# Delaying three pieces of work: projections in a narrow cross attention, and a copy and an addition in self attention

## The edit

Narrow attention: the two halves of a key projection are issued after the chunks 12 and 18 instead of 9 and 15 and the first half of a value projection after 24 instead of 21; VectorE and ScalarE take them up three chunks later too. Self attention, both layers: ScalarE copies the output of the step two back before the first two exponentials of a step instead of after them. Differential self attention: GpSimd adds the second half of a pair four steps behind the widening instead of two.

```diff
--- before.py
+++ after.py
@@ -1218,13 +1218,13 @@
                         pe.wait_ge(masked, 1 + 2 * min(a + FIRST, N))
                         pe.wait_ge(v_ready, 1 + 2 * min(a + CG, N))
                         add_up(a - 1)
-                    if c == 9 and kb is not None:
+                    if c == 12 and kb is not None:
                         pe.wait_ge(o_ready, 1 + a)
                         project_keys(kb, 0, ps_p)
-                    if c == 15 and kb is not None:
+                    if c == 18 and kb is not None:
                         pe.wait_ge(masked, 1 + 2 * kb + 1)
                         project_keys(kb, 1, ps_p)
-                    if c == 21 and vb is not None:
+                    if c == 24 and vb is not None:
                         pe.wait_ge(o_ready, 1 + a)
                         pe.wait_ge(masked, 1 + 2 * min(a + FIRST + 1, N))
                         project_values(vb, 0, ps_p)
@@ -1279,11 +1279,11 @@
                 kb, vb = k_block(a), v_block(a)
                 for c in range(CH):
                     exponents(a, c)
-                    if c == 13 and kb is not None:
+                    if c == 16 and kb is not None:
                         take_high(kb, 0)
-                    if c == 19 and kb is not None:
+                    if c == 22 and kb is not None:
                         take_high(kb, 1)
-                    if c == 25 and vb is not None:
+                    if c == 28 and vb is not None:
                         take_values(vb, 0, ps_p)
                 if a + 1 < G:
                     take_maximum(a + 1)
@@ -1373,9 +1373,9 @@
                             take_maximum(a + 1, i)
                     if c == 6 and a:
                         divide(a - 1)
-                    if c == 11 and kb is not None:
+                    if c == 14 and kb is not None:
                         mask_keys(kb, 0, ps_p)
-                    if c == 17 and kb is not None:
+                    if c == 20 and kb is not None:
                         mask_keys(kb, 1, ps_p)
                 if a + 1 < G:
                     finish_maximum(a + 1)
@@ -1722,9 +1722,9 @@
             for e in range(0, 16, 2):
                 take_spread(e)
             for n in range(STEPS):
-                exponents(n, 0)
                 if n >= 2:
                     copy_out(n - 2)
+                exponents(n, 0)
                 exponents(n, 1)
             copy_out(STEPS - 2)
             copy_out(STEPS - 1)
@@ -1869,11 +1869,11 @@
             pool.wait_ge(const_in, 48)
             pool.tensor_copy(sel[:, :], sel_land[:, :]).then_inc(fixed, 1)
             pool.wait_ge(fixed, 5)
-            for n in range(STEPS + 2):
+            for n in range(STEPS + 4):
                 if n < STEPS:
                     spread_wide(n)
-                if diff and n >= 2 and n % 2:
-                    join(n - 2)
+                if diff and n >= 4 and n % 2:
+                    join(n - 4)
 
 
 LAMBDA_INIT = 0.8 - 0.6 * float(np.exp(-0.3 * 12))
```

## The computation

```python
def _L1_xattn_ref(queries, keys, values, valid_lens, Wq, Wk, Wv, Wo):
    q = split_heads(queries @ Wq)          # 4 x 16 heads x 256 x 16
    k = split_heads(keys @ Wk)             # 4 x 16 heads x 4096 x 16
    v = split_heads(values @ Wv)
    scores = jnp.einsum('bhqd,bhkd->bhqk', q, k) / jnp.sqrt(jnp.float32(hd))
    mask = jnp.arange(skv)[None, None, None, :] < valid_lens[:, None, None, None]
    scores = jnp.where(mask, scores, NEG)
    p_attn = jax.nn.softmax(scores, axis=-1)
    out = jnp.einsum('bhqk,bhkd->bhqd', p_attn, v)
    ...
    return out @ Wo

def _L1_attn_ref(...):                     # differential self attention, 16 pairs of heads
    attn1 = sdpa(q1, k1)                   # softmax(q1 k1^T * scale) @ v
    attn2 = sdpa(q2, k2)
    ...
    o = attn1 - lam * attn2
    ...
    return o @ W_proj + b_proj

# x of shape (4, 256, 256)
x = x + _L0_xattn_ref(_layernorm(x, axis=-1), ctx_1024, ...)
x = x + _L0_attn_ref(_layernorm(x, axis=-1), ...)      # plain self attention, 16 heads of 16
x = x + _L0_ffn_ref(_layernorm(x, axis=-1), ...)
x = x + _L1_xattn_ref(_layernorm(x, axis=-1), ctx_1024, ctx_1024, _lenS2, ...)
x = x + _L1_attn_ref(_layernorm(x, axis=-1), ...)
x = x + _L1_ffn_ref(_layernorm(x, axis=-1), ...)
```

## Baseline

| | |
|---|---|
| time, median of 3 (lowest, highest) | 4752.34 us (4751.19, 4753.76) |
| the profiled execution, time and span | 4754.62 us, 4752.7 us |
| busy: PE, DVE, ACT, POOL | 4166.2 (88%), 2741.3 (58%), 2186.9 (46%), 1537.8 (32%) us |
| steps of the narrow attention with projections, 3055 to 3775 us of the span | PE busy 686.83 of 720 us, DVE 494.99, ACT 407.90, granted clock 0.99 |
| steps of the narrow attention without, 3790 to 4100 us | PE busy 299.36 of 310 us, DVE 220.01, ACT 191.54, granted clock 1.00 |
| differential self attention, 4215 to 4400 us | PE busy 121.07 of 185 us, DVE 98.34, ACT 71.83, POOL 55.22, granted clock 0.77 |

### Its profile

The page is one execution under the profiler, slowest core; times in us unless marked ns, Lnnn a source line. Parts: engine busy times, 40 slices in busy tenths (PEclk is TensorE's granted clock), DMA queues, the critical chain, the costliest instruction groups (busy, mean ns, idle before and its releaser), DMA issues. The chain is left out here.

```text
span 4752.7 us, 77711 instructions
## 1 busy us (share of the span) xinstructions
PE 4166.2 (88%) x26758; PEld 2832.8 (60%) x26758; DVE 2741.3 (58%) x4163; ACT 2186.9 (46%) x3893; POOL 1537.8 (32%) x1213
## 2 busy tenths in 40 slices
PE   3799999999999999999977895899999999766499
PEld 1576766666766666766644794555555555333265
DVE  4566555555655556555536412566666677465566
ACT  2455655555555555555524211355555566333111
POOL 2355655555655555565502202200000000023000
PEclk8899999999999999999988897899999999877699
DMA  5744444444444434334220384744444322100011
GB/s 194 247 153 157 148 167 161 160 142 157 157 161 158 170 138 164 128 139 142 86 74 8 131 321 146 228 141 147 134 136 151 115 69 61 29 1 1 13 38 42
DMA packets 217082, 607.29 MB, mean 128 GB/s; under 512 B 43277, under 2 KB 128525, under 8 KB 162445
## 3 DMA queue, kind: packets, MB, share of 16 engines
q1 hardware_dynamic: 214048, 594.34, 37.2%
q0 software_dynamic: 2688, 8.39, 0.5%
HBM read 508.26 MB, written 94.37 MB: 127 GB/s over the span
## 5 line engine op out<-in xcount | busy, mean ns | idle before, releaser
L792 POOL TENSOR_TENSOR wa_acc<-wa_acc,wa_probs 128x512 f32<-128x512 f32 x930 | 1214.7, 1306 | 559.3 <-ACT wa_probs L623 507.1
L677 DVE TENSOR_REDUCE wa_mx<-wa_ps_m 128x2 f32<-128x1024 f32 x512 | 626.6, 1224 | 571.7 <-PE wa_ps_m L494 568.2
L623 ACT ACTIVATE wa_probs<-wa_ps_s 128x512 f32<-128x512 f32 x1024 | 557.5, 595 | 604.2 <-PE wa_ps_s L437 549.8
L1316 DVE TENSOR_REDUCE na_mx<-na_ps_m 128x1 f32<-128x512 f32 x1024 | 639.2, 682 | 207.0 <-PE na_ps_m L1153 207.0
L1264 ACT ACTIVATE na_probs<-na_ps_s 128x512 f32<-128x512 f32 x1024 | 549.8, 600 | 402.7 <-PE na_ps_s L1168 397.3
L436 PE MATMUL wa_ps_s<-wa_qh,wa_keys 128*128 128x256 f32 x2048 | 564.0, 307 | 39.1 <-ACT wa_probs L623 35.8
L448 PE MATMUL wa_ps_o<-wa_probs,wa_values 128*64 128x256 f32 x4096 | 557.4, 393 | 0.0
L437 PE MATMUL wa_ps_s<-wa_ql,wa_keys_one 128*128 128x256 f32 x2048 | 517.7, 285 | 0.0
L436 PEld LDWEIGHTS wa_ps_s<-wa_qh,wa_keys 128*128 128x128 f32 x2048 | 394.1, 192 | 163.3 <-issue 84.7
L462 PE MATMUL wa_ps_k<-wa_ctx,wa_w_k 128*128 128x512 f32 x1536 | 414.2, 406 | 49.3 <-DMA wa_ctx<-ctx_split 49.3
L1153 PE MATMUL na_ps_m<-na_keys,na_q 98*128 98x512 f32 x1024 | 419.1, 417 | 28.4 <-DVE na_mx L1316 17.4
(11 more groups left out here) (334 smaller groups left out, 5108.6 us busy)
## 6 DMA issues: line engine op xcount, KB each, us to landing
wa_ctx<-ctx_split SPq DMA_DIRECT2D x256, 1024.0 KB, 4.9
na_ctx<-ctx_split SPq DMA_DIRECT2D x56, 1024.0 KB, 6.6
na_keys<-k_rows SPq DMA_DIRECT2D x192, 256.0 KB
ctx_split<-wa_stage SPq DMA_DIRECT2D x32, 1024.0 KB, 3.9
wa_land<-in_ctxT SPq DMA_DIRECT2D x32, 512.0 KB, 6.4
ge_w_b<-in_w_rows SPq DMA_DIRECT2D x8, 2048.0 KB
k_rows<-na_k_high SPq DMA_DIRECT2D x64, 256.0 KB, 2.4
k_rows<-na_k_low SPq DMA_DIRECT2D x64, 256.0 KB, 2.2
```

What stands on the lines that cost most here:

```text
L623: act.activation(probs[:, c % R, :], ps_s[c % 2][:, :], ACT.Exp).then_inc(exp_done, 1)
L677: dve.tensor_reduce(mx[:, half, :, k], ps_m[:, :, :], AX.X, ALU.max).then_inc(m_taken, 1)
L792: pool.tensor_tensor(acc[:, :], acc[:, :], probs[:, c % R, :], ALU.add).then_inc(summed, 1)
L1316: dve.tensor_reduce(mx[:, j, u:u + 1], ps_m[n % RM][:, :], AX.X, ALU.max).then_inc(m_taken, 1)
```

## A guess before measuring

The prediction took VectorE's loop to bound the differential self attention after the change. Savings of 48 us there, 3 us from ScalarE's copy and 10 us in the narrow attention gave 4752.3 - 61 = 4691 us, range 4677 to 4708.

## On the chip

Faster: a run takes 1.6% less time than it did.

The kernel after took 4676.34 us (median of 4, 4674.28 to 4678.0) against 4753.05 us before: 76.7 us less, a ratio of 0.9836 with a 95% interval of 0.9819 to 0.9853.

A forecast was written before the change was run, and what follows sets the result against it.

The forecast's parts named there:

- the two large terms: Savings forecast in the differential self attention, 48 us, and in the narrow attention, 10 us.
- the addition on GpSimd held up the widening behind it: Differential self attention: addition two steps too early for its inputs, so the q widening is late; TensorE stood 49.1 us, 14 times.
- 15 pairs at 12.34 - 9.10 = 3.2 us, 48 us: Differential self attention: a pair of steps falls from 12.34 us to two of 4.55, saving 48 us over 15 pairs.
- a step without the stall: Differential self attention before: a step where TensorE does not stand for GpSimd's widening, read as 4258.88 - 4254.33 = 4.55 us.
- the loop on VectorE: Differential self attention: shift, two maxima, split, take out and TensorE's turn before the next shift end last; 4.55 us a step.
- ScalarE's copy ahead of the exponentials: Self attentions: removes up to 11.0 us of TensorE waits in the differential one, mostly hidden by VectorE; 3 us for both.
- 0.5 us of each 1.46 us, 10 us: Narrow attention: TensorE's 1.46 us wait for the division before each first key projection, 21 times, shrinks by about 0.5 us each.
- The strongest way to the other side: Value copy delays queries 1 us in 24 steps, self attention stays TensorE-bound at clock 0.77: 4766 us; slower had chance 0.01.

## Looking back

### Why the prediction missed: two terms counted TensorE's standing and left out its clock

The main cause of the outcome is the later addition on GpSimd. With that move alone the kernel took 4698.97 us beside 4759.51 us for the kernel before on the same chip (ratio 0.9877, interval 0.986 to 0.9893), and the differential self attention, from its first to its last widening, took 134.1 us instead of 190.9. The later projections in the narrow attention gave 19.4 us of their stage on their own (ratio 0.9953), and ScalarE's earlier copy on its own some 3 to 4 us (ratio 0.999). The whole change took 76.7 us off where 61 were forecast, and the 4676.34 us lie 0.7 us below a range that began at 4677. The step that failed is the same in the two large terms: each took the time in which TensorE stood, and put at nothing what its clock would give back once it no longer did. By the steps of the traces that is some 9 us in the self attention and 7.7 us in the narrow attention, 17 us of the 77.7 us between the two spans; the rest, some 61 us, is what was forecast.

- **That the addition on GpSimd held up the widening behind it, and that moving it takes the stall away: right.** TensorE's wait of 49.1 us for the widened q went to nothing, with that move alone as with all three.

- **What it would give, 15 pairs at 12.34 - 9.10 = 3.2 us, 48 us: too small; here the step failed.** The stage gave 56.1 us. The 4.55 us of "a step without the stall" was read from one such step of the kernel before and taken as the step of the loop on VectorE, but TensorE ran at a granted clock of 0.76 in it, and its neighbours were longer still: 5.23 us at 0.55, 5.46 us at 0.53, 4.63 us at 0.64, with TensorE busy in them from end to end. In the kernel after, at a clock of 1.00, the steps took 4.24 and 4.51 us, 8.75 us a pair and not 9.10. Step by step, the 13 pairs with a stall gave 53 us. In each, the stalled step went from mostly 7.93 us, whatever the clock in it, to 4.51 us: 43.5 us, which is the stall itself. The step behind it went from 4.54 to 5.46 us, the longer the lower its clock, to 4.25 us: 9.2 us, which goes with the clock, at which the same 36 matmuls were busy 5.46 us instead of 3.38. No run sets the two apart, since the clock came back whenever the stall went; the split is read from these steps.

  Of the rest, 4.1 us lie at the end, where the last widening stood behind an addition and started 4.6 us after its shift instead of 0.5; the steps before the first stall took 0.7 us more. That 43.5 + 4.1 - 0.7 = 47 us, the part without the clock, is so close to the forecast 48 is luck: the pair of 12.34 us that was read was the shortest of 12, whose mean was 12.85 us (154.3 us from 4207.17 to 4361.43), its other end was 0.35 us too long, and 15 pairs were counted for 13.

- **That the loop on VectorE ends last behind the change: right.** With the maxima taken over half the keys only (the rest of each maximum left out, all else as after) the step fell from 4.35 to 3.80 us and the time to 4661.64 us. It did not fall by the full 1.05 us of the two shorter reductions, as an operation of VectorE then lay beside GpSimd's widening and waited 0.50 us for its end.

- **ScalarE's copy ahead of the exponentials, 3 us for both self attentions: right in size, wrong as to where.** It moved nothing in the steps: 71.0 us in the plain self attention with and without, 191.3 against 190.9 us in the differential one. TensorE lost its wait for the copy and had 3.6 us more of the wait for the widening. What it gave lies at the ends, from the last widening to the last copy: 10.2 us instead of 11.6 in the plain self attention, and, with the addition already moved, 10.1 instead of 11.5 in the differential one.

- **The narrow attention, 0.5 us of each 1.46 us, 10 us: right for the ordinary step, and here too the clock was left out.** The stage gave 18.2 us. The wait of 1.46 us for the division became one of 0.66 us for the first reduction behind it, 0.8 us less; the matmuls of the next two chunks did not stand, but their weight loads waited 0.30 us each, and TensorE was busy 0.25 us longer in the step. So an ordinary step fell from 34.83 to 34.27 us on average, 11 us in 20 steps. But 5 of the 20 steps of the kernel before took 36.4 us: in the one from 3187.52 to 3223.86 us the granted clock was 0.95 instead of 1.00 and the same 240 matmuls were busy 34.69 us instead of 33.18. These went with the longer wait: the three kernels with the projections in their old place had five to seven such steps, the five kernels with later ones none, and each of the slow stretches began within 0.7 us of the end of a wait of 1.5 us for the division. That is the other 7.7 us. The wait that would be left stood in the kernel before too: in its last steps, which have no projection, TensorE waited at this very place 5.9 us in 9 cases, 0.66 us each.

- **The strongest way to the other side, a value copy that holds up the next query and a self attention bound by TensorE at a low clock: did not come.** TensorE's weight loads waited for the query copy 8.5 us in 20 steps before and after, and the clock of the self attention rose with the stall's end.

The medians of the three moves timed alone add up to more than the whole (60.5 + 23.7 + 4.1 = 88 us), but their intervals are 9 to 16 us wide; the ratios multiply to 0.9821, within the interval of the whole change, 0.9819 to 0.9853. The stages of the two profiled executions add up to 56.1 + 18.2 + 2.9 + 1.4 = 78.6 us, beside 77.7 us between the two spans.

### What to carry to other kernels

An engine that helps two others serves them in its own order: put the piece whose inputs come late behind the piece that somebody waits for, late enough that its inputs are there when its turn comes. Before you take a "step without the stall" from a trace as what will be left, look at TensorE's granted clock in it and in its neighbours, and average over several; a step right behind a stall is the wrong one. Where steps of one form come in two lengths, look at the clock in the longer ones: taking away a wait can give back more than the wait. When a wait in an instruction list is moved back, look in a stretch of the same kernel that already lacks the moved work: it shows the wait that will be left.

### What the runs showed of the hardware

An operation of VectorE on 8 numbers per partition, from SBUF to SBUF (the split of the maximum, a tensor_scalar), takes 0.17 us alone and did not end until GpSimd's running tensor_tensor had ended: with the shorter maxima 0.67 us beside a widening of 1.89 us, with the addition one step later up to 0.85 us beside two in a row, ending 0.03 us after GpSimd, or 0.04, in every case of the differential self attention. Reductions from PSUM (1.21 to 1.23 us each, alone or beside a widening) and the shift, whose first input is in PSUM (0.42 us), ran beside the same widening with no change. In the kernel with the addition one step later this made up 8.8 us of the 9.7 us by which the stage was longer than with two steps. The Trainium skill, SBUF — State Buffer, "Who interferes with whom", has VectorE and GpSimd share one pair of SBUF ports, taken for a whole instruction, by tensor_scalar in its two-port modes but not by an operation with at most one SBUF input outside them; by that rule, the traces agree, with the split blocked and the reductions not. In which mode the split ran, no row shows.

TensorE's granted clock did not stay low in the differential self attention for want of work in a step: the same instructions, closed up, ran at 1.00. Before, it stood at 0.77 to 0.92 in 12 of the 13 steps in which TensorE waited and at 0.53 to 0.78 in the steps behind them, so part of the cost of a stall showed in the next step. A much shorter wait was followed by a fall too: in the narrow attention before, the clock fell right behind TensorE's wait of 1.47 us for a division in 5 of 20 steps, at 1.00 before it, and each such step was 1.5 us longer; with the wait at 0.66 us it did not fall in any.
